# The first half of a convolution and attention kernel: steps without a loop, v and y written in place, three buffers of x, transposes in the convolution's banks, the products with v one step later

## The chip, the core and the metric

The kernel runs on one core of a Trainium2 chip. The metric is the device time of one execution in microseconds; the profile's times are microseconds from the first instruction to the last unless marked ns. TensorE multiplies and transposes, VectorE and ScalarE empty PSUM and do arithmetic, GpSimd works between SBUF tiles, SyncE issues the DMAs.

## The reference, cut to what matters

32 images of 16 x 16 tokens with 128 channels pass through three residual layers, all in float32.

```python
x = x + conv3x3_grouped(group_norm(x)) + bias        # 8 groups of 16 channels
t = layer_norm(tokens(x)); t1 = attention(t)         # 8 heads of 16, 64 landmarks (Nystrom)
#   q, k, v = split(layer_norm(t) @ w_qkv); landmarks are means over 4 tokens
#   attn1 = softmax(q kl^T); attn2 = softmax(ql kl^T); attn3 = softmax(ql k^T)
#   out = attn1 @ pinv(attn2) @ (attn3 @ v) + conv_33_along_tokens(v)
#   pinv: 6 iterations from attn2^T / (max row sum * max column sum), over all images
#   t = tokens(x) + t * omega + out @ w_out + b_out
t = t + net(layer_norm(t))                           # decode, 7 small layers, one-hot add
```

One number over all images, the scale of pinv, divides the work in two halves.

## The kernel before, in words

A unit is two images, 512 tokens in four tiles of 128; there are 16 units. The first half makes, unit by unit, the convolution, the norms, q, k, v, attn2, the softmax of attn3 and its product with v. It runs as a software pipeline of steps: step u works on attention of unit u (`back`), on the projections of unit u+1 (`proj`), on the convolution of unit u+2 (`conv_`) and on the group norm of unit u+3 (`front`), and on the column sums of unit u-1 (`sums`). `steps` (L381) runs -3 to 1 written out, then 2 to 11 as a loop of two steps a pass, then 12 to 15 written out. Every engine has its own `run` (L432 SyncE, L601 TensorE, L793 VectorE, L903 ScalarE, L995 GpSimd), executed in order; semaphores join them.

- SyncE: `load(u+3)` waits for `add_t` of unit u+1 (`since(eng, s_t, u, 2)`), then come the stores of q, v and y of unit u+1 and of attn2 (`a_dram`) of unit u, each behind its own wait. Ahead of all steps stand `toeplitz()` (the residual's band matrix, written to DRAM and read back) and `late_loads()`.
- x has two buffers by parity. Units 0 and 1 are loaded with the constants, unit 2 in step -1.
- VectorE writes v into a two-buffer `v_s` with a column of ones after each pair of heads, and SyncE copies it to `v_all`; GpSimd writes y into `y_s`, and SyncE copies it to `y_all`.
- TensorE's step (L601): `sim` of the first two head pairs, `column_sums`, `x_by_channel` (transposes of x, L468), five taps, `attn2_sim`, `group_mean`, `sim` of the other pairs, transposes of the normed tokens, four taps, q, `group_var`, v, k, `attn3_by_token` of image 0, `conv_by_token`, `attn3_by_token` of image 1, `attn3_v` (L585). The transposed attention of both images goes through two PSUM banks, `ring`, so the second image waits for ScalarE's copies of the first (`s_e3t`), and the next `sim` for its own.
- The residual (L639) runs behind all steps: for each of 8 heads four products of 128 x 128 by 512 columns.

The second half (from about 390 us) is written out group by group; it reads `v_all` in `add_res` (L1595) on GpSimd and `y_all` in `add_y` on VectorE.

Of the kernel before, what the change touches and what calls it, by code (L numbers as in the profile page):

```python
# [32 lines left out]
FRONT = 3  # L33
SG = LM + D
# [55 lines left out]
def build(nc, x, conv_w, conv_b, ln_g, ln_b, w_qkv, w_out, b_out, res_k, omega, ffn_w, ffn_b, out):  # L90
# [13 lines left out]
    with ctx:  # L104
# [14 lines left out]
        v_all = sb("v_all", [P, NU * UT, C])  # L119
# [41 lines left out]
        xs = sb("xs", [P, 2, UT, C], actx)  # L161
# [7 lines left out]
        v_s = sb("v_s", [P, 2, UT, PAIRS, VS], actx)  # L169
        y_s = sb("y_s", [P, 2, UT, C], actx)  # L170
# [34 lines left out]
        s_x = sems("x_loaded", 2)  # L205
# [7 lines left out]
        def load_x(eng, u, par):  # L213
            eng.dma_start(xs[:, par, :, :], x_v[bass.ds(u, 1)].rearrange("u p t c -> p (u t) c")).then_inc(s_x[par], 16)

        with nc.Block() as block:
            @block.sync
            def _(eng):
                load_x(eng, 0, 0)
                for dst, src in loads:  # L220
                    eng.dma_start(dst, src, allow_slow_non_contiguous=True).then_inc(s_w, 16)
                load_x(eng, 1, 1)
                eng.wait_ge(s_w, 16 * len(loads))

            @block.gpsimd
            def _(eng):
# [30 lines left out]
                eng.memset(v_s[:, :, :, :, 2 * D:VS], 1.0).then_inc(s_made, 1)  # L257
# [49 lines left out]
        ring = [bank[5], bank[6]]  # L307
        W_COLS = 2 * PAIRS * VS
# [18 lines left out]
        s_y = sem("y_stored")  # L327
# [12 lines left out]
        s_vst = sems("v_stored", 2)  # L340
        s_yst = sems("y_stored_by_unit", 2)
# [27 lines left out]
        v_by_image = v_all[:, :, :].rearrange("p (i b) c -> p i b c", b=2)  # L369
# [11 lines left out]
        def steps(eng, run):  # L381
# [5 lines left out]

            for s in range(-FRONT, 2):
                at(s)
            with eng.Fori(1, NU // 2 - 2, 1) as i:  # L390
                for par in range(2):
                    run(i * 2 + par, par, True, True, True, True, True)
            for s in range(NU - 4, NU):
                at(s)

        with nc.Block() as block:
            @block.sync
            def _(eng):
# [33 lines left out]
                def run(u, par, front, conv_, proj, back, sums):  # L432
                    if front and not (isinstance(u, int) and u + FRONT < 2):
                        load(u + FRONT, 1 - par)
                    if proj:
                        since(eng, s_qd, u + 1)
                        eng.dma_start(q_dram[bass.ds(u + 1, 1)].rearrange("u p c -> p (u c)"), qsb[:, 1 - par, :])\
                           .then_inc(s_qst[1 - par], 16)
                        since(eng, s_vd, u + 1)
                        eng.nop(nofuse=True)  # L440
# [1218 lines left out]
```

## Time and profile before

| | us |
|---|---|
| median of 3 runs (949.20, 952.15, 951.51) | 951.51 |
| the profiled execution | 955.19 |
| its span | 953.5 |
| TensorE busy, of the span | 811.6 (85%) |
| VectorE / ScalarE / GpSimd busy | 613.5 / 430.2 / 316.1 |
| mean granted clock of TensorE | 0.953 |

Busy time is an average over stages. The steps of the first half end at about 359 us, the residual at 389; what a change there is worth is read from TensorE's order in that stretch and from what it waits for.

### The profile page before, as it was taken

The numbers are of one execution on the slowest core, as the hardware profiler recorded it, in microseconds if no ns is written. First come the engines' busy times: TensorE is split into PE (matmuls) and PEld (weight loads), VectorE is DVE, ScalarE is ACT, GpSimd is POOL, SyncE is SP. The second block draws the span as 40 slices with busy tenths as digits, with TensorE's granted clock in tenths as the row PEclk, the third lists the DMA queues.
The fourth block names the chain that finished last, engine by engine and source line by source line (L and its number), as shares of the span: only waits on it lengthen the run. The fifth ranks groups of instructions, "written<-read, shape, count | busy, mean of one in ns | idle before, by whom it ended". The sixth has DMA issues, their size and how long they took to land.

```text
span 953.5 us, 34970 instructions
## 1 busy us (share of the span) xinstructions
PE 811.6 (85%) x14618; PEld 580.7 (61%) x14618; DVE 613.5 (64%) x2279; ACT 430.2 (45%) x937; POOL 316.1 (33%) x497
## 2 busy tenths in 40 slices
PE   3169888898899879799899899899999998998975
PEld 2045555555656554597767667767767768767552
DVE  3147686777777742478757666666667577487452
ACT  0024453455445451255445546545545545555433
POOL 1334454655655720200600701502403404206114
PEclk9679998999999979899999999999999999999987
DMA  4422232222322210201011010010010010010000
GB/s 136 106 56 57 58 82 74 67 55 76 89 55 69 78 57 1 67 1 47 3 29 41 3 46 25 4 46 25 2 47 25 2 46 25 2 47 3 23 2 22
DMA packets 86052, 40.54 MB, mean 43 GB/s; under 512 B 56748, under 2 KB 77740, under 8 KB 85932
## 3 DMA queue, kind: packets, MB, share of 16 engines
q1 hardware_dynamic: 85932, 38.80, 15.0%
q8 instruction: 92, 1.51, 0.7%
q14 instruction: 28, 0.23, 0.1%
HBM read 15.46 MB, written 15.21 MB: 32 GB/s over the span
## 4 chain that ended last, share of the span: by engine, by line
PE 40%; DVE 14%; POOL 2%; issue 1%; SPq 0%; ACT 0%; DVEq 0%; DMA 0%; POOLq 0%
PE psum L1163 19%; PE psum L1253 6%; PE psum L1202 4%; PE psum L1208 4%; PE psum L1219 2%; POOL o_t L1598 2%; DVE dt L1408 2%; PE psum L1249 1%; PE psum L1260 1%; DVE e L1436 1%; DVE mx L1435 1%; DVE bst L1455 1%; DVE st L1397 1%; DVE t L1452 1%; PE psum L1233 1%
## 5 line engine op out<-in xcount | busy, mean ns | idle before, releaser
L1163 PEld LDWEIGHTS psum<-dt,s2c 64*64 64x64 f32 x3072 | 114.1, 134 | 43.4 <-issue 43.3
L1163 PE MATMUL psum<-dt,s2c 64*64 64x80 f32 x3072 | 127.3, 233 | 15.0 <-DVE et L1410 15.0
L1315 ACT ACTIVATE s2c<-psum 128x256 f32<-128x256 f32 x192 | 73.8, 384 | 139.4 <-PE psum L1163 137.4
L1163 PE MATMUL psum<-st 64*64 64x80 f32 x3072 | 127.5, 235 | 2.0 <-DVE st L1426 1.4
L1163 PEld LDWEIGHTS psum<-st 64*64 64x64 f32 x3072 | 115.8, 137 | 18.0 <-issue 15.7
L1597 POOL TENSOR_TENSOR seen<-ones 128x1 f32<-128x1 f32 x16 | 3.1, 194 | 372.2 <-DVE o_t L1444 372.2
L1408 DVE SCALAR_TENSOR_TENSOR dt<-st,psum 128x256 f32<-128x256 f32 x192 | 79.2, 412 | 34.4 <-ACT s2c L1315 34.3
L1322 ACT ACTIVATE st<-psum 128x256 f32<-128x256 f32 x160 | 59.8, 384 | 54.0 <-PE psum L1163 52.3
L496 PE MATMUL psum<-pad,wconv 64*64 64x256 f32 x1152 | 78.1, 416 | 0.0
L1202 PE MATMUL psum<-klblk,b_q 128*128 128x512 f32 x128 | 68.2, 636 | 10.2 <-DVE e L1436 10.2
L891 ACT ACTIVATE e<-psum,nm 128x256 f32<-128x256 f32 x128 | 50.2, 475 | 56.6 <-DVE nm L753 56.2
L1426 DVE TENSOR_TENSOR st<-psum,et 128x64 f32<-128x64 f32 x160 | 32.9, 220 | 60.7 <-ACT st L1322 59.4
L496 PEld LDWEIGHTS psum<-pad,wconv 64*64 64x64 f32 x1152 | 44.5, 145 | 23.6 <-issue 11.5
L941 POOL TENSOR_TENSOR gr<-gve,mhalf 128x2 f32<-128x2 f32 x16 | 11.3, 709 | 128.4 <-DVE gve L693 128.4
L1606 POOL TENSOR_SCALAR xn<-t,bmv,brs 128x128 f32<-128x128 f32 x64 | 51.6, 816 | 1.5 <-issue 1.5
L1328 ACT ACTIVATE e<-e 128x512 f32<-128x512 f32 x64 | 40.1, 628 | 21.5 <-DVE e L1436 21.0
L1436 DVE TENSOR_TENSOR e<-psum,mx 128x512 f32<-128x512 f32 x64 | 44.3, 692 | 2.2
L753 DVE TENSOR_REDUCE nm<-psum 128x2 f32<-128x512 f32 x64 | 41.2, 685 | 5.6 <-PE psum L555 5.2
L1435 DVE TENSOR_REDUCE mx<-psum 128x8 f32<-128x512 f32 x64 | 43.6, 681 | 0.5 <-PE psum L1202 0.5
L468 PE MATMUL psum<-ident,xs 128*128 128x128 f32 x64 | 12.7, 332 | 35.7 <-DMA xs<-in_x 32.0
L1410 DVE TENSOR_TENSOR et<-psum,st 128x64 f32<-128x64 f32 x192 | 41.7, 217 | 0.0
L1409 DVE SCALAR_TENSOR_TENSOR dt<-st,psum 128x64 f32<-128x64 f32 x192 | 41.0, 214 | 0.0
(198 smaller groups left out, 1604.9 us busy)
## 6 DMA issues: line engine op xcount, KB each, us to landing
xs<-in_x SPq DMA_DIRECT2D x16, 256.0 KB, 3.6
q_dram<-qsb SPq DMA_DIRECT2D x16, 256.0 KB, 2.0
v_all<-v_s SPq DMA_DIRECT2D x16, 256.0 KB, 3.6
y_all<-y_s SPq DMA_DIRECT2D x16, 256.0 KB, 3.5
a_dram<-a_st SPq DMA_DIRECT2D x16, 256.0 KB, 3.4
aw<-a_dram SPq DMA_DIRECT2D x64, 64.0 KB, 2.4
b_q<-q_dram SPq DMA_DIRECT2D x16, 256.0 KB, 2.8
out<-fin SPq DMA_DIRECT2D x8, 512.0 KB, 3.3
```

Source lines behind the costliest of these rows:

```text
L496: ins = eng.matmul(ps_c[half][img * HALF_C:(img + 1) * HALF_C, 0:TOK], wconv[r, tap, r], pad[r, par, img, dy:dy + SIDE, dx:dx + SIDE], sta ...
L891: ins = eng.activation(e3[:, img, k, :], ring[b][:, img * TOK:(img + 1) * TOK], ACT.Exp, bias=nm3[:, 2 * k + img:2 * k + img + 1])
L1163: ins = eng.matmul(ps_p[q][r, i * SG:(i + 1) * SG], lhs[r, un, pr.start + i, 0:LM], rhs[r, un, pr.start + i, :], start=True, stop=True, sk ...
L1202: eng.matmul(ps_b[un][t % 2][:, :], b_q[:, un, t * P:(t + 1) * P], klblk[:, un, t // 2, :, :], start=True, stop=True).then_inc(s_sm[un], 1)
L1253: ins = eng.matmul(dst, fwm[:, n - 1, :], src[:, half, :], start=True, stop=True)
L1315: eng.activation(s2c[:, un, pr, :], src[:, :, 0:LM], ACT.Copy, scale=0.25).then_inc(s_s2, 1)
L1322: eng.activation(st[:, un, pr, 0:LM], src[:, :, 0:LM], ACT.Copy).then_inc(s_ec, 1)
L1408: eng.scalar_tensor_tensor(dt[:, un, pr, r], st[:, un, pr, r], 3.0, src[:, :, r], ALU.mult, ALU.add)
L1410: eng.tensor_tensor(et[:, un, pr, :], src[:, :, w], st[:, un, pr, w], ALU.add).then_inc(s_e, 1)
L1435: sim[un].done(eng.tensor_reduce(mx, src, AX.X, ALU.max))
L1436: eng.tensor_tensor(e1[:, un, t % 2, :].rearrange("p (h m) -> p h m", h=HEADS), src, mx.rearrange("p (h o) -> p h o", o=1).broadcast_to([P ...
L1606: eng.tensor_scalar(xn[:, un, t, :], t2[:, un, t, :], bmv[:, un, t, 0:1], brs[:, un, t:t + 1], ALU.subtract, ALU.mult)
```

## The change

The steps -3 to 15 are all written out. x has three buffers (unit u in buffer u mod 3): units 0 to 2 are loaded with the constants, and the load of u+3 waits for `add_t` of unit u. `v_all` gets the column of ones itself, 33 numbers for each pair of heads, and `copy_v` writes it directly in one instruction; `make_y` writes `y_all`. The stores of v and y on SyncE's queue go. `attn3_by_token` of the second image writes to the two banks of the convolution (`turned`), whose next taps wait for its copies. `attn3_v` of unit u-1 follows `column_sums` in step u; `keep_column_sums` and `copy_w` of VectorE follow it there. The residual's two products off the diagonal become 32 x 32.

```diff
+XB = 3
-        v_all = sb("v_all", [P, NU * UT, C])
+        v_all = sb("v_all", [P, NU * UT, PAIRS, VS])
...
+        turned = [bank[5], bank[6], bank[1], bank[2]]
...
-            for s in range(-FRONT, 2):
-                at(s)
-            with eng.Fori(1, NU // 2 - 2, 1) as i:
-                for par in range(2):
-                    run(i * 2 + par, par, True, True, True, True, True)
-            for s in range(NU - 4, NU):
+            for s in range(-FRONT, NU):
                 at(s)
...
-                load_x(eng, 1, 1)
+                for u in range(1, XB):
+                    load_x(eng, u)
...
-                def load(u, par):
-                    since(eng, s_t, u, 2)
-                    load_x(eng, u, par)
+                def load(u):
+                    since(eng, s_t, u, XB)
+                    load_x(eng, u)
...
                     if proj:
                         since(eng, s_qd, u + 1)
...
-                        since(eng, s_vd, u + 1)
-                        eng.nop(nofuse=True)
-                        eng.dma_start(v_all[:, bass.ds((u + 1) * UT, UT), :]...
-                        since(eng, s_y, u + 1)
-                        eng.nop(nofuse=True)
-                        eng.dma_start(y_all[:, bass.ds((u + 1) * UT, UT), :], y_s[:, 1 - par, :, :])...
...
                 def conv(u, par, tap):
                     if tap == 0:
+                        for k in range(2, 4):
+                            since(eng, s_e3t[k], u, 3)
...
-                            since(eng, s_e3t[2 + b], u, 1)
+                            since(eng, s_e3t[b], u, 1)
...
-                        if k >= 2:
-                            since(eng, s_e3t[k - 2], u)
+                        if k == 2:
+                            since(eng, s_cvt, min(u + 2, NU - 1) if isinstance(u, int) else u + 2)
                         for p in range(PAIRS):
-                            ins = eng.transpose(ring[tile][:, p * P:(p + 1) * P],
+                            ins = eng.transpose(turned[k][:, p * P:(p + 1) * P],
...
                 def attn3_v(u, par):
-                    since(eng, s_vd, u)
-                    since(eng, s_wd, u, 1)
-                    since(eng, s_csd, u, 1)
-                    front = u + FRONT
-                    since(eng, s_gve, min(front, NU - 1) if isinstance(u, int) else front)
...
                 def column_sums(u, par):
                     since(eng, s_a, u)
-                    since(eng, s_wd, u)
+                    since(eng, s_wd, u, 1)
+                    front = u + FRONT
+                    since(eng, s_gve, min(front, NU - 1) if isinstance(u, int) else front)
...
                     if sums:
                         column_sums(u - 1, 1 - par)
+                        attn3_v(u - 1, 1 - par)
...
                         attn3_by_token(u, 1)
-                        attn3_v(u, par)
...
-                        for b in range(2):
-                            ins = eng.matmul(res_bank(h, a)[:, :], toep[:, h, b, a * P:(a + 1) * P],
-                                             v_by_image[:, :, b, h * D:(h + 1) * D], start=(b == 0), stop=(b == 1))
+                        eng.matmul(res_bank(h, a)[:, :], toep[:, h, a, a * P:(a + 1) * P],
+                                   v_of_head(h, a), start=True, stop=False,
+                                   skip_group_check=True)
+
+                    low, high = slice(0, CT), slice(P - CT, P)
+                    for a, rows, cols in ((0, low, high), (1, high, low)):
+                        ins = eng.matmul(res_bank(h, a)[cols, :],
+                                         toep[rows, h, 1 - a, a * P + cols.start:a * P + cols.stop],
+                                         v_of_head(h, 1 - a, rows), start=False, stop=True,
+                                         skip_group_check=True)
...
                 steps(eng, run)
                 eng.wait_ge(s_toep, 16 * HEADS)
...
+                column_sums(NU - 1, (NU - 1) % 2)
+                attn3_v(NU - 1, (NU - 1) % 2)
                 for h in range(HEADS):
                     residual(h)
-                    if h == 1:
-                        column_sums(NU - 1, (NU - 1) % 2)
...
                 def copy_v(u, par):
                     since(eng, s_v, u)
-                    stored(eng, s_vst[par], u, par, 2)
-                    for t in range(UT):
-                        ins = eng.tensor_tensor(v_s[:, par, t, :, 0:2 * D],
...
+                    eng.tensor_tensor(v_all[:, u * UT:(u + 1) * UT, :, 0:2 * D],
...
                     if sums:
                         keep_column_sums(u - 1)
+                        copy_w(u - 1)
...
-                    if back:
-                        copy_w(u)
...
+                    o = o_t[:, un, :, :].rearrange("p t (k c) -> p t k c", k=PAIRS)
+                    u = g * 2 + un
+                    eng.tensor_tensor(o, o, v_all[:, u * UT:(u + 1) * UT, :, 0:2 * D], ALU.add).then_inc(s_on[un], 1)
```

## Rows read from the trace of the kernel before

**Rows 1.** Page, parts 2 and 5: granted clock in 40 slices; the transposes of x.

```profile
PEclk9679998999999979899999999999999999999987
...
L468 PE MATMUL psum<-ident,xs 128*128 128x128 f32 x64 | 12.7, 332 | 35.7 <-DMA xs<-in_x 32.0
```

**Rows 2.** Timeline of TensorE, opening: start, duration, instructions, idle before with its releaser.

```profile
50.58 1.12 PE L468 MATMUL psum<-ident,xs 128*128 128x128 f32 x4 [23.07 <-DMA xs<-in_x]
...
67.56 1.12 PE L468 MATMUL psum<-ident,xs 128*128 128x128 f32 x4 [3.83 <-DMA xs<-in_x]
```

**Rows 3.** Timeline of SyncE's queue, opening: start and duration of each issue.

```profile
47.55 0.41 SPq L214 DMA_DIRECT2D xs<-in_x  x1
59.81 0.37 SPq L437 DMA_DIRECT2D q_dram<-qsb  x1
```

**Rows 4.** Timeline of TensorE, one step of the loop.

```profile
205.28 0.66 PE L468 MATMUL psum<-ident,xs 128*128 128x128 f32 x4 [0.53 <-DMA xs<-in_x]
205.86 2.39 PE L496 MATMUL psum<-pad,wconv 64*64 64x256 f32 x40
...
212.90 1.12 PE L522 MATMUL psum<-nts,wqkv 128*128 128x512 f32 x2
...
220.23 1.29 PE L585 MATMUL psum<-v_s,e3t 128*32 128x33 f32 x128 [1.56 <-ACT e3t L901]
221.95 1.13 PE L555 MATMUL psum<-ksb,qpair 32*128 32x256 f32 x8 [0.43 <-issue]
...
223.52 0.65 PE L468 MATMUL psum<-ident,xs 128*128 128x128 f32 x4
```

**Rows 5.** Timeline of VectorE, the same step.

```profile
209.31 0.69 DVE L760 TENSOR_REDUCE mx<-psum 128x8 f32<-128x512 f32 x1 [1.20 <-PE psum L538]
...
214.95 0.69 DVE L724 TENSOR_REDUCE qsum<-qsb 128x128 f32<-128x512 f32 x1 [1.20 <-ACT qsb L879]
...
216.08 0.15 DVE L693 TENSOR_SCALAR gve<-psum 128x2 f32<-128x2 f32 x1
...
217.06 1.00 DVE L697 SCALAR_TENSOR_TENSOR gnb<-gms,gr 128x2 f32<-128x2 f32 x1
...
220.62 0.41 DVE L710 BATCH_NORM_AGGREGATE lmv<-lst 128x2 f32<-128x6 f32 x4
...
225.36 1.15 DVE L716 TENSOR_SCALAR nx<-ts,lmv,lsc 128x128 f32<-128x128 f32 x4
```

**Rows 6.** Timeline of GpSimd, the same step.

```profile
217.00 1.05 POOL L983 TENSOR_TENSOR a_st<-e,rr 128x512 f32<-128x512 f32 x1
...
224.42 0.20 POOL L956 TENSOR_TENSOR lsc<-lsc 128x4 f32<-128x4 f32 x1
```

**Rows 7.** Timeline of SyncE's queue in two steps of the loop.

```profile
201.60 0.59 SPq L214 DMA_DIRECT2D xs<-in_x  x1
...
219.04 0.70 SPq L449 DMA_DIRECT2D a_dram<-a_st  x1
```

**Rows 8.** Timeline of TensorE, the first step of the loop.

```profile
107.40 0.30 PE L595 MATMUL psum<-hind,a_st 128*32 128x2 f32 x14 [1.90 <-issue]
...
108.29 3.88 PE L496 MATMUL psum<-pad,wconv 64*64 64x256 f32 x40
```

**Rows 9.** Timeline of TensorE, the last steps and the residual.

```profile
296.52 0.66 PE L468 MATMUL psum<-ident,xs 128*128 128x128 f32 x4 [0.16 <-DMA xs<-in_x]
...
311.45 1.29 PE L585 MATMUL psum<-v_s,e3t 128*32 128x33 f32 x128 [1.55 <-ACT e3t L901]
...
327.53 1.29 PE L585 MATMUL psum<-v_s,e3t 128*32 128x33 f32 x128 [0.83 <-ACT e3t L901]
...
358.69 7.13 PE L645 MATMUL psum<-v_all,toep 128*128 128x512 f32 x16
...
381.58 7.13 PE L645 MATMUL psum<-v_all,toep 128*128 128x512 f32 x16
```

**Rows 10.** Instructions of line 1598: count, ns min/median/max, first and last start.

```profile
L1598 POOL TENSOR_TENSOR o_t<-o_t,v_all x16: 1262/1272/1280, 456.7 to 921.6; 128x512 f32<-128x512 f32 x16
```

More of the change, by code:

```diff
@@ L367, in build, with v_of_head @@
         s_c5 = sem("dve_landmark_steps")
-        v_by_image = v_all[:, :, :].rearrange("p (i b) c -> p i b c", b=2)
+        def v_of_head(h, b, rows=slice(0, P)):
+            c = (h % 2) * D
+            return v_all[rows, :, h // 2, c:c + D].rearrange("p (i b) c -> p i b c", b=2)[:, :, b, :]
         def res_bank(h, a):
@@ L432, in run @@
                 def run(u, par, front, conv_, proj, back, sums):
-                    if front and not (isinstance(u, int) and u + FRONT < 2):
-                        load(u + FRONT, 1 - par)
+                    if front and u + FRONT >= XB:
+                        load(u + FRONT)
                     if proj:
                         since(eng, s_qd, u + 1)
-                        eng.dma_start(q_dram[bass.ds(u + 1, 1)].rearrange("u p c -> p (u c)"), qsb[:, 1 - par, :])\
-                           .then_inc(s_qst[1 - par], 16)
-                        since(eng, s_vd, u + 1)
-                        eng.nop(nofuse=True)
-                        eng.dma_start(v_all[:, bass.ds((u + 1) * UT, UT), :].rearrange("p t (k c) -> p (t k) c", k=PAIRS),
-                                      v_s[:, 1 - par, :, :, 0:2 * D].rearrange("p t k c -> p (t k) c"))\
-                           .then_inc(s_vst[1 - par], 16)
-                        since(eng, s_y, u + 1)
-                        eng.nop(nofuse=True)
-                        eng.dma_start(y_all[:, bass.ds((u + 1) * UT, UT), :], y_s[:, 1 - par, :, :])                           .then_inc(s_yst[1 - par], 16)
+                        eng.dma_start(q_dram[u + 1], qsb[:, 1 - par, :]).then_inc(s_qst[1 - par], 16)
                     if back:
@@ L464, in x_by_channel @@
                 def x_by_channel(u, par):
-                    stored(eng, s_x[par], u, par)
+                    eng.wait_ge(s_x[u % XB], 16 * (u // XB) + 16)
                     since(eng, s_pad, u, 1)
                     for t in range(UT):
-                        ins = eng.transpose(ps_x[:, t * P:(t + 1) * P], xs[:, par, t, :], ident[:, :])
+                        ins = eng.transpose(ps_x[:, t * P:(t + 1) * P], xs[:, u % XB, t, :], ident[:, :])
                     ins.then_inc(s_xt, 1)
@@ L585, in attn3_v @@
                                     ins = eng.matmul(ps_w[j * CT:(j + 1) * CT, o:o + VS], e3t[:, img, tile, c:c + CT],
-                                                     v_s[:, par, 2 * img + tile, p, :],
+                                                     v_all[:, u * UT + 2 * img + tile, p, :],
                                                      start=(tile == 0), stop=(tile == 1), skip_group_check=True)
@@ L658, in _ @@
                 eng.wait_ge(s_toep, 16 * HEADS)
-                for par in range(2):
-                    eng.wait_ge(s_vst[par], 16 * NU // 2)
+                column_sums(NU - 1, (NU - 1) % 2)
+                attn3_v(NU - 1, (NU - 1) % 2)
                 for h in range(HEADS):
                     residual(h)
-                    if h == 1:
-                        column_sums(NU - 1, (NU - 1) % 2)
                     if h == 5:
@@ L846, in _ @@
                 steps(eng, run)
+                keep_column_sums(NU - 1)
+                copy_w(NU - 1)
                 for h in range(HEADS):
                     copy_residual(h)
-                    if h == 1:
-                        keep_column_sums(NU - 1)
                     if h == 3:
@@ L978, in norm_attn2 @@
                     stored(eng, s_ast[par], u, par, 2)
-                    if isinstance(u, int) and u > 1:
-                        since(eng, s_cs, u, 2)
-                    elif not isinstance(u, int):
-                        since(eng, s_cs, u, 2)
+                    since(eng, s_cs, u, 2)
                     eng.tensor_tensor(a_st[:, par, :, :], e2[:, :, :], rr2[:, :].rearrange("p (n o) -> p n o", o=1)
```

48 lines of the change are left out of this document (18 added, 30 removed).

## The prediction

> **What bounds the kernel now.** I read the page first, then TensorE's timeline of the first half, then the timelines of the other engines over one step of it. The costliest idle time of TensorE in the first half is ahead of the transposes of x: they waited 32.0 us for the load of x in all [rows 1]. Two waits make most of it: 23.07 us in the opening and 3.83 us one step later [rows 2]. SyncE's queue shows why. x of unit 2 was issued only at 47.55, because the loads for the residual matrix and the late weights stood ahead of it on the queue [rows 3].
>
> In a steady step TensorE sets the pace. From one transpose of x to the next lie 18.24 us, of which 1.56 are a wait for ScalarE's copy of the last attention tile ahead of `attn3_v`, and 0.43 are "issue" at the loop's back edge [rows 4]. That leaves 18.24 - 1.56 - 0.43 = 16.25 us of work in TensorE's order. VectorE, GpSimd and SyncE are read to see which of them would become late if TensorE ran at 16.25 [rows 5 to 7]. After longer idle stretches TensorE also pays in clock: behind 1.90 us of idleness five taps of the convolution took 3.88 us where they usually take 2.39 [rows 4, 8], and the slices whose granted clock is 6 to 8 tenths hold such stretches, in part at the lower level of 1.2 GHz [rows 1].
>
> **The opening.** x of unit 2 is now loaded with the constants and so no longer behind the residual matrix. The 23.07 us wait goes. What is late next is x of unit 3. It is issued in step 0, behind the late weights and the store of q of step -1. The late weights end at 47.55 whatever TensorE does; the store of q costs 0.37 us to issue [rows 3]. The loads of x took 47.55 to 50.58 = 3.03 us to TensorE's start, and in a steady step 201.60 to 205.28 = 3.68, with other transfers beside it [rows 2, 4, 7]. I take 3.35, between the two: 47.55 + 0.37 + 0.05 + 3.35 = 51.3 in place of 67.56. Step -1 doesn't spoil this: before it took 67.56 - 50.58 - 3.83 = 13.2 us [rows 2], and it starts near 28, when the old wait began, so it ends well before 51. Gain 16.2 (15.9 to 16.6).
>
> **One steady step.** `attn3_v` is moved behind the next step's first products, so the 1.56 us wait is covered by `sim` and `column_sums`; without the loop the 0.43 goes. Three cycles then compete for the period.
>
> TensorE alone: 16.25.
>
> VectorE's cycle: from the reduction of q to the end of the token moments 214.95 to 221.03 = 6.08; GpSimd's chain to the token scale 221.03 to 224.62 = 3.59; `norm_tokens` 1.15; from the attn2 maximum to the next reduction of q 209.31 to 214.95 = 5.64 [rows 5, 6]. Sum 16.46. `copy_w` moves within VectorE's queue from behind the token moments to behind the first maxima, ahead of `channel_moments` and `norm_tokens`; both wait for others there and it fits into GpSimd's 3.59. `copy_v` becomes one instruction; I cost that at nothing, because the following `gnb` starts at 217.06 and ends with GpSimd's `a_st` at 218.05 [rows 5, 6], and `a_st` doesn't move.
>
> The load of x: SyncE's queue still has it behind the store of `a_st`. With the stores of v and y gone, nothing else stands between. Transposes of x to q: 205.28 to 212.90 = 7.62 [rows 4]; q to its reduction 2.05; reduction to the end of `gve` 1.28; to the end of `a_st` 1.82 [rows 5, 6]; issue of the store 0.70 with hand-overs, taken as 0.9 (0.7 to 1.1); landing of x 3.35 (3.03 to 3.68) [rows 2, 7]. Sum 17.0 (16.5 to 17.55). This is the longest of the three, so I forecast 17.0, with TensorE still waiting some 0.75 us a step for x. The third buffer takes away the wait for the addition of t, not the place in the queue.
>
> The Trainium skill bears on one term of it. "DMA: Bandwidth & Descriptors", section "Anatomy of one DMA — SWDGE (gpsimd) path", fits 2.0 us and the bytes at 436 GB/s: an estimate of 2.6 us for 256 KB on the path it measured. By that the period would be TensorE's 16.25; the rows on this queue, 3.03 and 3.68, disagree.
>
> From x of unit 3 to x of unit 15 lie twelve periods: before 296.52 - 67.56 = 228.96 [rows 2, 9]. After, 12 x 17.0, plus 2.0 for the first of them, which again starts on a cold TensorE (3.88 - 2.39 = 1.5 on the taps, and about 0.5 on the transposes [rows 4, 8]): 206. Gain 23.0. Some 7 of these are stretches like that of rows 8 in steps 1 to 5, which I take to be gone with the loop and the long waits.
>
> **The end of the steps.** From x of unit 15 to the first residual product before: 358.69 - 296.52 = 62.17 [rows 9]. The waits ahead of `attn3_v` go in steps 12, 13 and 14: 1.55 + 0.83 + 0.83 = 3.2, step 14 taken like step 13 [rows 9]. In the last two steps, which have no convolution, `attn3_v` (1.29 [rows 4]) can also fill other waits; that is worth 0 to 2.8. I take 1.8: gain 5.0 (3.2 to 6).
>
> **Residual.** Two heads took 7.13, so one took 3.5 with four wide products [rows 9]. Two of the four become 32 x 32 products on opposite corners, of the same 512 columns. The nearest row is the convolution, whose 20 quarter-array products of 256 columns (two records each) took 2.39, 0.12 each [rows 4], while one wide product of 512 columns takes 7.13 / 8 = 0.89: half the columns should take 0.45 on a whole array, so four ran beside each other. If the two small ones overlap, a head takes 2.65 instead of 3.5; if they don't, nothing is gained. I take the first, with a little lost: gain 6.5 (0 to 6.9).
>
> Against this speaks the Trainium skill, "TensorEngine Tiling (Array Packing)", section "Key Properties": changing the tiling mode drains TensorE, which would happen twice a head. No figure of it is needed: in the steady step transposes on the whole array are followed by quarter-array taps 0.58 us after they start [rows 4], which leaves no visible drain. At 0.1 us a change, an estimate from that row, the gain would be 4.9.
>
> **Second half.** Only the addition of v on GpSimd changes, whose operand now has a gap after each 32 numbers. It takes 1.27 us, 16 times [rows 10]. The same engine's `a_st`, with a repeated operand, takes 1.05 [rows 6]. Cost taken as 0 (-3 to +3).
>
> **Sum.** 16.2 + 23.0 + 5.0 + 6.5 = 50.7 us. The profiled execution took 955.19 (span 953.5 and 1.7 around it), so it would be 904.5; the median of the three runs, 951.51, is 3.7 lower, so I forecast 901.
>
> **The rivals.** (1) *TensorE sets the pace*: x lands early enough, period 16.25 to 16.5. For it: the sums differ by little, and fewer transfers share the engines. Against: both landings seen. Gain 12 x 0.75 = 9 more: 892. This is also what the Trainium skill's fit of 2.6 us, named above, would make of it. Chance 0.22. (2) *The step keeps more than 17.5 us*: x lands at 3.7 or later, VectorE's cycle (16.46, nearly no slack) and the load push each other, or cold stretches as in rows 8 come back. At the old 18.24 it is 12 x 1.24 = 15 less: 916. Chance 0.2. (3) *Code fetch*, on the other side: the straight code holds all steps once, and TensorE waits for it as at 107.40, 1.90 us, with the cold taps behind it 3.4 us an event [rows 8]. The gain is gone at 50.7 / 3.4 = 15 events, one a step; with two in each of 16 steps it is 901 + 32 x 3.4 = 1010. Against it: steps 12 and 13 are straight code already and show no such idle row, the wait ahead of `attn3_v` apart [rows 9]. Chance 0.03. The forecast's own case, period 16.5 to 17.5, gets 0.55, with a range of its own of 894 to 909.
>
> **How the numbers follow.** The range reaches from rival 1 with the residual and the end of the steps at their best, 892 - 2 - 2 = 888, to rival 2 at 916. About 0.3% (2.9 us) is what a measurement can tell from no change: all cases but rival 3 are far below it. Faster 0.96, same 0.01, slower 0.03.
>
> **What would show it.** Right: the transposes of unit 2 near 28 us and of unit 3 near 51; no wait ahead of `attn3_v`; transposes of x every 17 us, still with a wait for the load of under 1 us; residual heads 2.7 us apart. Wrong: "issue" rows of over 1 us on TensorE in the steps; convolutions of 3.8 us; a wait of VectorE's maxima that moves from step to step; a residual of 3.5 us a head; a slower `o_t` on GpSimd.

## The result and the profile after

The changed kernel took 919.72 us (median of four executions, 915.81 to 922.03), the kernel before 951.83 (949.2 to 953.96) on the same chip: ratio 0.962, 95% interval 0.958 to 0.966. On the median of 951.51 that the forecast was made against, the ratio gives 915.5. The profiled execution took 919.08 with a span of 917.3, 36.2 less than the 953.5 before; the stages below are compared in these two. In all ratios of this document, executions more than 1.5% longer than the fastest of the same kernel are left out, which concerns only two of the four of e4_attn3_end, the profiled one among them.

| stage, us | before | after | gained | forecast |
|---|---|---|---|---|
| start to the transposes of x of unit 3 | 67.56 | 54.09 | 13.5 | 16.2 |
| on to x of unit 15, twelve steps | 228.96 | 215.05 | 13.9 | 23.0 |
| on to the first residual product | 62.17 | 60.88 | 1.3 | 5.0 |
| on to pinv's first product | 35.43 | 31.13 | 4.3 | 6.5 |
| on to the end | 559.38 | 556.15 | 3.2 | 0 |

TensorE's timeline after, opening (start, duration, instructions, idle before with its releaser), against [rows 2]:

```profile
29.00 0.63 PE L453 MATMUL psum<-ident,xs 128*128 128x128 f32 x4 [0.96 <-ACT pad L845]
...
54.09 1.11 PE L453 MATMUL psum<-ident,xs 128*128 128x128 f32 x4 [9.69 <-DMA xs<-in_x]
55.13 3.98 PE L483 MATMUL psum<-pad,wconv 64*64 64x256 f32 x40
```

SyncE's queue after, opening, against [rows 3]:

```profile
20.79 10.76 SPq L408 DMA_DIRECT2D band<-in_res_k  x8
...
49.81 0.34 SPq L425 DMA_DIRECT2D fbc<-in_ffn_b  x1
50.19 0.37 SPq L433 DMA_DIRECT2D q_dram<-qsb  x1
50.60 0.43 SPq L213 DMA_DIRECT2D xs<-in_x  x1
```

The 23.07 us wait for x of unit 2 is gone. What is late next is unit 3, as the prediction said, but SyncE gets to its load at 50.60: the scatter of `res_k` took 10.76 us to issue. Before, it took this:

```profile
20.26 8.66 SPq L412 DMA_DIRECT2D band<-in_res_k  x8
```

Two steps of the changed kernel on TensorE, against [rows 4]. The first begins with the transposes of x at 126.93, the last row begins the step after the ones shown:

```profile
123.13 1.27 PE L567 MATMUL psum<-v_all,e3t 128*32 128x33 f32 x126 [0.33 <-ACT e3t L886]
126.67 0.32 PE L567 MATMUL psum<-v_all,e3t 128*32 128x33 f32 x2 [2.28 <-issue]
126.93 1.12 PE L453 MATMUL psum<-ident,xs 128*128 128x128 f32 x4
127.97 3.40 PE L483 MATMUL psum<-pad,wconv 64*64 64x256 f32 x40
...
144.66 0.66 PE L453 MATMUL psum<-ident,xs 128*128 128x128 f32 x4
145.24 2.39 PE L483 MATMUL psum<-pad,wconv 64*64 64x256 f32 x40
...
155.35 1.13 PE L519 MATMUL psum<-nts,wqkv 128*128 128x512 f32 x2 [0.68 <-ACT qsb L864]
...
160.62 1.29 PE L567 MATMUL psum<-v_all,e3t 128*32 128x33 f32 x128 [0.32 <-ACT e3t L886]
161.83 0.66 PE L453 MATMUL psum<-ident,xs 128*128 128x128 f32 x4
```

No transposes of x wait here. The 1.56 us ahead of `attn3_v` have shrunk to 0.32. In their place stand a stop of 2.28 us near the end of `attn3_v`, in which TensorE waits for nothing that the profile shows, with taps of 3.40 us behind it, and a wait of 0.68 for ScalarE's copy of q (`qsb`) ahead of k.

The same over the twelve steps, by groups of TensorE's instructions (busy time, mean ns, idle before and its releasers): the changed kernel from 54.2 to 269.2, where 9.69 of the 10.7 are the opening's wait,

```profile
L483 PE MATMUL psum<-pad,wconv 64*64 64x256 f32 x864 | 57.6, 401 | 2.1 <-issue 2.1
...
L567 PE MATMUL psum<-v_all,e3t 128*32 128x33 f32 x1536 | 16.6, 198 | 8.8 <-issue 4.8 <-ACT e3t L886 3.9
...
L519 PE MATMUL psum<-nts,wqkv 128*128 128x512 f32 x24 | 13.0, 623 | 2.6 <-ACT qsb L864 2.4
...
L453 PE MATMUL psum<-ident,xs 128*128 128x128 f32 x49 | 9.6, 323 | 10.7 <-DMA xs<-in_x 10.7
```

and the kernel before from 67.7 to 296.6, where 3.83 of the 8.9 are the opening's:

```profile
L496 PE MATMUL psum<-pad,wconv 64*64 64x256 f32 x864 | 57.2, 409 | 0.0
L555 PE MATMUL psum<-ksb,qpair 32*128 32x256 f32 x192 | 27.2, 398 | 2.2 <-issue 2.2
...
L585 PE MATMUL psum<-v_s,e3t 128*32 128x33 f32 x1536 | 15.5, 197 | 18.7 <-ACT e3t L901 18.7
...
L468 PE MATMUL psum<-ident,xs 128*128 128x128 f32 x49 | 9.1, 311 | 9.1 <-DMA xs<-in_x 8.9
...
L595 PE MATMUL psum<-hind,a_st 128*32 128x2 f32 x384 | 5.4, 173 | 2.0 <-issue 1.9
```

The wait for the attention tile fell from 18.7 to 3.9, that for x from 5.1 to 1.0. Against it "issue" rose from 4.1 to 6.9 and a wait of 2.4 for q's copy is new. The convolution took 57.2 and then 57.6 us, so on the whole nothing was won back there: its cold first taps (3.78, 3.88 and 4.55 us before; 3.98, 3.40 and 3.40 after; 2.39 when warm) cost 1.4 us less, and the stops that split other taps cost about as much. Sum: 14.8 + 4.1 - 2.8 - 2.4 = 13.7, of 13.9 measured; beside it 1.8 us of smaller waits went, and TensorE was busy 1.5 us longer.

VectorE after, the stretch of 150 us, and GpSimd beside it, against [rows 5, 6]:

```profile
138.05 0.69 DVE L713 TENSOR_REDUCE qsum<-qsb 128x128 f32<-128x512 f32 x1 [1.32 <-ACT qsb L864]
...
150.21 0.16 DVE L676 TENSOR_TENSOR gdev<-gmv,gms 128x2 f32<-128x2 f32 x1
150.40 1.19 DVE L677 TENSOR_TENSOR gsq<-gdev 128x2 f32<-128x2 f32 x1
...
155.33 0.69 DVE L713 TENSOR_REDUCE qsum<-qsb 128x128 f32<-128x512 f32 x1 [1.32 <-ACT qsb L864]
...
157.44 1.00 DVE L686 SCALAR_TENSOR_TENSOR gnb<-gms,gr 128x2 f32<-128x2 f32 x1 [0.22 <-POOL gr L926]
```

```profile
150.30 1.28 POOL L956 TENSOR_TENSOR y_all<-y_all,bo 128x512 f32<-128x512 f32 x1
...
157.38 1.05 POOL L963 TENSOR_TENSOR a_st<-e,rr 128x512 f32<-128x512 f32 x1
```

An operation on two columns takes 1.19 us while GpSimd adds `bo` to y beside it; `gnb` takes 1.00 beside `a_st`, as it did before. In the kernel before, neither `gdev` nor `gsq` ever took more than 0.163; now one of the two takes 0.42 to 1.21 in seven of the twelve steps.

The residual and the addition of v in the second half, against [rows 9, 10]: TensorE's timeline, and the durations of line 1580 (ns, min/median/max):

```profile
330.02 1.98 PE L628 MATMUL psum<-v_all,toep 128*128 128x512 f32 x4
331.94 1.05 PE L634 MATMUL psum<-v_all,toep 32*32 32x512 f32 x4
332.92 1.98 PE L628 MATMUL psum<-v_all,toep 128*128 128x512 f32 x4
...
335.81 2.08 PE L628 MATMUL psum<-v_all,toep 128*128 128x512 f32 x4
...
338.85 2.08 PE L628 MATMUL psum<-v_all,toep 128*128 128x512 f32 x4
```

```profile
L1580 POOL TENSOR_TENSOR o_t<-o_t,v_all x16: 1171/1181/1189, 423.8 to 886.1; 128x512 f32<-128x512 f32 x16
```

### The profile page after: what moved, and what is told of

Same layout as the page of the kernel before. It is cut to its first block, busy times and chain, and to the rows that moved or that the text cites. A ratio compares the mean times of both kernels' runs of the same rounds, so it can differ in the third digit from the quotient of the medians.

```text
span 917.3 us, 34269 instructions
## 1 busy us (share of the span) xinstructions
PE 805.5 (88%) x14618; PEld 572.6 (62%) x14618; DVE 612.0 (67%) x2231; ACT 429.9 (47%) x937; POOL 313.9 (34%) x497
## 3 DMA queue, kind: packets, MB, share of 16 engines
q8 instruction: 111, 1.82, 0.9%
## 4 chain that ended last, share of the span: by engine, by line
PE 39%; DVE 16%; POOL 2%; issue 2%; SPq 0%; ACT 0%; DVEq 0%; DMA 0%; POOLq 0%
PE psum L1143 18%; PE psum L1233 7%; PE psum L1182 4%; PE psum L1188 3%; POOL o_t L1580 2%; PE psum L1199 2%; DVE dt L1388 2%; DVE e L1416 2%; PE psum L1229 1%; PE psum L1240 1%; DVE mx L1415 1%; DVE bst L1435 1%; DVE st L1377 1%; DVE t L1432 1%; PE psum L1213 1%
## 5 line engine op out<-in xcount | busy, mean ns | idle before, releaser
L1143 PEld LDWEIGHTS psum<-st 64*64 64x64 f32 x3072 | 114.3, 135 | 18.6 <-issue 16.4
L1406 DVE TENSOR_TENSOR st<-psum,et 128x64 f32<-128x64 f32 x160 | 32.7, 218 | 59.6 <-ACT st L1302 55.7
L876 ACT ACTIVATE e<-psum,nm 128x256 f32<-128x256 f32 x128 | 50.2, 475 | 30.5 <-DVE nm L740 29.8
L483 PEld LDWEIGHTS psum<-pad,wconv 64*64 64x64 f32 x1152 | 45.1, 144 | 26.0 <-issue 14.2
L882 ACT ACTIVATE e<-e 128x512 f32<-128x512 f32 x16 | 10.1, 630 | 85.9 <-DVE e L749 85.9
L1308 ACT ACTIVATE e<-e 128x512 f32<-128x512 f32 x64 | 40.1, 628 | 21.6 <-DVE e L1416 21.1
```

The lines of the kernel that those rows point to most:

```text
L483: ins = eng.matmul(ps_c[half][img * HALF_C:(img + 1) * HALF_C, 0:TOK], wconv[r, tap, r], pad[r, par, img, dy:dy + SIDE, dx:dx + SIDE], sta ...
L876: ins = eng.activation(e3[:, img, k, :], ring[b][:, img * TOK:(img + 1) * TOK], ACT.Exp, bias=nm3[:, 2 * k + img:2 * k + img + 1])
L1143: ins = eng.matmul(ps_p[q][r, i * SG:(i + 1) * SG], lhs[r, un, pr.start + i, 0:LM], rhs[r, un, pr.start + i, :], start=True, stop=True, sk ...
```

## The experiments

The theory was that the nine us missing in the steps are TensorE's stops for code and a cycle through VectorE that the new order made longer. Its rivals were that the load of x holds the steps, as the prediction had it, that the stops come from the dense order of the products whatever the code, and that they are code queued behind the data of x.

Each kernel is the changed kernel with one edit, or several where that is said. Ratios are to the kernel before, run beside it on the same chip; the kernels ran on several chips, so it is the ratios that are compared. The last four columns are of each kernel's profile: transposes of x of unit 3, the twelve steps, from the first residual product to pinv's first, and all "issue" idleness of TensorE in the first half with its number of stops.

| kernel | median us | ratio (95%) | x(3) | 12 steps | residual | issue |
|---|---|---|---|---|---|---|
| changed | 919.72 | 0.962 (0.958 to 0.966) | 54.09 | 215.1 | 31.1 | 8.1, 9 |
| e1_loop | 927.27 | 0.972 (0.969 to 0.976) | 55.77 | 215.8 | 30.4 | 6.0, 3 |
| e1_straight | 929.63 | 0.975 (0.970 to 0.980) | 56.07 | 219.6 | 30.4 | 14.2, 11 |
| e2_ahead | 910.08 | 0.954 (0.950 to 0.957) | 42.95 | 217.2 | 32.6 | 10.1, 10 |
| e3_psum | 910.85 | 0.955 (0.951 to 0.961) | 52.77 | 206.6 | 31.3 | 8.1, 8 |
| e4_attn3_end | 951.86 | 0.987 (0.979 to 0.995) | 53.79 | 248.1 | 31.1 | 12.1, 8 |
| e5_wide_residual | 925.20 | 0.968 (0.964 to 0.971) | 53.06 | 216.3 | 36.0 | 10.6, 10 |
| e6_one_ring | 942.83 | 0.988 (0.984 to 0.993) | 52.94 | 236.1 | 31.1 | 10.9, 10 |
| e7_two_x | 932.37 | 0.978 (0.974 to 0.983) | 67.86 | 216.6 | 31.1 | 5.7, 7 |
| e8_loop_psum | 916.56 | 0.960 (0.956 to 0.964) | 57.02 | 207.3 | 30.5 | 7.2, 3 |
| e9_psum_ahead | 902.65 | 0.945 (0.941 to 0.950) | 41.99 | 209.0 | 31.3 | 11.7, 9 |
| e10_no_x_in_steps | 904.43 | 0.944 (0.941 to 0.948) | 44.96 | 209.3 | 31.2 | 10.3, 9 |
| e11_loop_ahead | 904.50 | 0.945 (0.942 to 0.947) | 42.44 | 206.9 | 32.7 | 5.8, 3 |

**e1_loop and e1_straight: is it the code?** Both store v and y through SyncE again and load x twice, once for TensorE and once for VectorE, so that the steps can stand in a loop; they differ in nothing but the loop, which the diff shows.

```diff
-            for s in range(-FRONT, NU):
-                at(s)
+            for s in range(-FRONT, 2):
+                at(s)
+            with eng.Fori(1, NU // 2 - 2, 1) as i:
+                for par in range(2):
+                    run(i * 2 + par, par, True, True, True, True, True)
+            for s in range(NU - 4, NU):
+                at(s)
```

> The changed kernel with steps 2 to 11 as a loop of two steps again. So that a loop is possible, x is loaded into two buffers for the transposes and a second time into two buffers for the addition of t, and v and y are stored by SyncE again, behind the loads of x, so that no load of x is late for it. Theory A, code fetch: TensorE's idle rows marked issue inside attn3_v and the convolution (7.2 us in the steps, with about 3 us of cold clock behind them in the changed kernel) are waits for code that the straight text has to fetch and the loop has at hand. Then they are gone in the loop but for its entry and about 0.4 us at each of 4 back edges, and it is 5 to 10 us faster than e1_straight, near 912. Rival B: they come from the dense order of attn3_v, column sums and taps, whatever the code; then the same rows stand in the loop, and with the back edges it is 2 us slower than e1_straight.

> The same as e1_loop with all steps written out: the partner for it. Theory A: issue rows of 5 to 9 us in the steps, as in the changed kernel, and a time within 3 us of the changed kernel's 920. Rival B: no difference to e1_loop beyond 2 us.

The stops follow the code. In the straight kernel there are eleven, 14.2 us; in e1_loop there are three, one of 0.89 us in the first pass of the loop, one of 3.50 behind it and one at the end of the last step, and none in the passes between. The kept traces also have the packets of the instruction queue. Every stop counted in the table ends 1.1 to 1.7 us after one of them has landed: in e1_loop one lands at 269.85 and TensorE goes on at 271.33, and between 113.94 and 268.89, inside the loop, not one is fetched.

```profile
271.33 0.34 PE L605 MATMUL psum<-v_s,e3t 128*32 128x33 f32 x9 [3.50 <-issue]
```

But the twelve steps gain only 3.8 us by the loop, and the whole kernel 2.4 us (927.27 against 929.63, with ratios whose intervals overlap) where 5 to 10 were expected. By groups of TensorE's instructions, 92 to 268 us of e1_loop:

```profile
L605 PE MATMUL psum<-v_s,e3t 128*32 128x33 f32 x1276 | 14.5, 198 | 3.2 <-ACT e3t L928 3.2
L557 PE MATMUL psum<-nts,wqkv 128*128 128x512 f32 x20 | 11.3, 645 | 6.2 <-ACT qsb L906 6.1
L491 PE MATMUL psum<-ident,xs 128*128 128x128 f32 x40 | 6.6, 286 | 2.6 <-DMA xs<-in_x 2.5
```

Where TensorE doesn't stop for code, k waits for q's copy, 0.6 us a step. So there is a second limit close behind the first.

**e2_ahead: is it the load of x?** x goes straight into the buffer of y, units 0 to 5 with the constants and the others six ahead.

```diff
-                for u in range(1, XB):
+                for u in range(1, 6):
                     load_x(eng, u)
...
+                    if u >= 0 and u + 6 < NU:
+                        load_x(eng, u + 6)
```

> The changed kernel with x loaded straight into y's place, units 0 to 5 with the constants and the others six units ahead: no load of x is ever late and none stands behind attn2's store. Theory of the prediction (the load's place in the queue sets the period at 17.0): the 9.7 us wait of the opening goes, the step falls from 17.9 to 16.5 on average, 920 to about 893. Rival: in the steps only 1.0 us of TensorE's idle time waits for x, and the copies of q and of the attention tiles by ScalarE (6.9 us) and the issue rows stay: only the opening is gained, 12 us with its cold taps, 908.

The transposes of unit 3 came 11.1 us earlier and no transposes of x waited in the steps, and still the twelve steps took 217.2 us. The chain of the load was not the longest.

**e3_psum: is it VectorE beside GpSimd?** `gdev` and `gnb` read the group means from PSUM, where TensorE left them, and no longer from their copy in SBUF.

```diff
-   eng.tensor_tensor(gdev[:, :], gmv[:, :, 0], gms[:, :], ALU.subtract)
+   eng.tensor_tensor(gdev[:, :], gmv[:, :, 0], ps_w[:, GM_COL:GM_COL + 2], ALU.subtract)
-   eng.scalar_tensor_tensor(gnb[:, :], gms[:, :], -1.0, gr[:, :], ALU.mult, ALU.mult)
+   eng.scalar_tensor_tensor(gnb[:, :], ps_w[:, GM_COL:GM_COL + 2], -1.0, gr[:, :], ALU.mult, ALU.mult)
```

> The changed kernel with two small VectorE operations (the deviation from the group mean, the group shift) reading the group mean from PSUM in place of its copy in SBUF; the column sums wait for the shift. Theory: these two operations take 0.65 and 1.00 us in place of 0.16 because they run beside GpSimd's addition for y and its a_st with both operands in SBUF, and that delay is what makes the copy of q late (TensorE's waits for q's copy 3.0 us, for the attention copies 3.9 us in the steps). With one operand in PSUM they take 0.16, and 3 to 7 us are gained: 914 to 917. Rival: the delay has slack, or the operations are as slow with PSUM: no change, 919 to 921.

VectorE of e3_psum, one step:

```profile
134.50 0.15 DVE L682 TENSOR_SCALAR gve<-psum 128x2 f32<-128x2 f32 x1
...
135.48 0.16 DVE L686 SCALAR_TENSOR_TENSOR gnb<-psum,gr 128x2 f32<-128x2 f32 x1 [0.22 <-POOL gr L926]
...
145.38 0.16 DVE L676 TENSOR_TENSOR gdev<-gmv,psum 128x2 f32<-128x2 f32 x1
145.57 0.56 DVE L677 TENSOR_TENSOR gsq<-gdev 128x2 f32<-128x2 f32 x1
```

`gnb` fell from 1.00 to 0.16, and `gdev` is 0.16 at each of its 16 times; `gsq`, whose operands both stay in SBUF, still takes 0.56 where GpSimd adds beside it. The waits for q's copy went, and the twelve steps took 8.5 us less: behind the first of them, 16.0 to 16.5 us where no stop falls into the step and 17.6 to 18.5 where one or two do. Waits for x came up in their place, 3.2 us in nine steps. The Trainium skill, "GPSIMD Engine Reference", section "Specifications", says that GpSimd and VectorE share SBUF interfaces and contend when VectorE's instruction has two SBUF inputs; the trace agrees, 1.00 us against 0.16 for the same instruction.

**e4_attn3_end and e6_one_ring: the two edits around the attention tile.** e4 puts `attn3_v` at the end of its own step; e6 sends the second image's transposes through `ring` again.

```diff
 # e4
                         column_sums(u - 1, 1 - par)
-                        attn3_v(u - 1, 1 - par)
...
                         attn3_by_token(u, 1)
+                        attn3_v(u, par)
 # e6
-        turned = [bank[5], bank[6], bank[1], bank[2]]
+        turned = [bank[5], bank[6], bank[5], bank[6]]
```

> One part undone: attn3_v stands at the end of its own step again, with copy_w behind the token moments; everything else is as in the changed kernel. Theory (the prediction's): TensorE waits there for ScalarE's copy of the last attention tile, 1.56 us a step before the change, so 14 steps grow by 1.0 to 1.5 us and the kernel takes 14 to 21 us more than the changed one, 934 to 941. Rival: the place of attn3_v is worth nothing, because a step is held by the cycle over VectorE (attn2's maximum to the copy of q) and the wait only moves: less than 5 us more, 920 to 925.

> One part undone: the transposes of the second image go through the same two PSUM banks as those of the first again, so the next step's first products wait for ScalarE's copies out of these banks; everything else is as in the changed kernel. Theory: that wait is the old one of 1.5 to 1.75 us at a new place, and behind it TensorE's clock falls as it did with attn3_v at the end of its step, so the kernel takes 18 to 35 us more than the changed one, 938 to 955. Rival: the products that were moved behind the first ones cover it and the wait is under 0.5 us, so this is 919 to 925.

Undoing either costs 24 to 25 us by the ratios (0.987 and 0.988 against 0.962), two thirds of what the change brought and more than the 14 to 21 that were expected of e4. The price of e4 is the less certain: its four executions lie between 938.6 and 956.6, and the interval of its ratio allows 16 to 32 us. In e6 the first product of a step waits for what `attn3_v` waited for before:

```profile
108.57 1.25 PE L540 MATMUL psum<-ksb,qpair 32*128 32x256 f32 x8 [1.71 <-ACT e3t L884]
...
110.19 1.97 PE L565 MATMUL psum<-v_all,e3t 128*32 128x33 f32 x128
112.09 1.01 PE L453 MATMUL psum<-ident,xs 128*128 128x128 f32 x4
```

Over its twelve steps that is 19.7 us in place of 3.9, and behind it, in the step shown, `attn3_v` takes 1.97 where it took 1.29 and the transposes 1.01 where they took 0.66; the granted clock from 110 to 113 us is 0.52, near the lower level of 1.2 GHz. Of e4's row in the table and of its profile only the wait is used here, 1.75 us ahead of `attn3_v`, 21.0 in the twelve steps.

**e5_wide_residual.**

```diff
-                    for a, rows, cols in ((0, low, high), (1, high, low)):
-                        ins = eng.matmul(res_bank(h, a)[cols, :],
...
+                        for b in range(2):
+                            ins = eng.matmul(res_bank(h, a)[:, :], toep[:, h, b, a * P:(a + 1) * P],
+                                             v_of_head(h, b), start=(b == 0), stop=(b == 1))
```

> One part undone: the residual's off-diagonal products are 128 x 128 again, four wide products a head. The trace of the changed kernel shows the residual stage 4.3 us shorter than before (35.4 to 31.1). Theory: the small products alone did that, so this takes 4 to 5 us more than the changed kernel, 924 to 925, and the stage is 35 us long. Rival: the stage gained because column_sums and its copies left it; then the small products gain under 1 us and this is 920 to 921.

The stage is 36.0 us long, 4.9 more; the ratio says 5. The small products alone did it.

**e7_two_x.** `XB = 2`, one line.

> One part undone: x has two buffers, so unit 2 is loaded in step -1, behind the residual matrix and the late weights, and each later load waits for the addition of t of the unit two before. Theory: only the opening loses, x of unit 3 transposes at 66 to 68 instead of 54, and the kernel takes 12 to 14 us more than the changed one, 931 to 934. Rival: the third buffer also hides the landing in the steps, and each of 12 loses another 0.7 to 1.5 us: 940 to 952.

TensorE's timeline of e7_two_x:

```profile
51.64 1.12 PE L453 MATMUL psum<-ident,xs 128*128 128x128 f32 x4 [24.95 <-DMA xs<-in_x]
...
67.86 1.12 PE L453 MATMUL psum<-ident,xs 128*128 128x128 f32 x4 [2.87 <-DMA xs<-in_x]
```

The two old waits are back, 15 us by the ratio, and the steps took 216.6, only 1.5 more. The wait for x is back in them too, 7.7 us in ten steps where the changed kernel has 1.0:

```profile
122.39 0.66 PE L453 MATMUL psum<-ident,xs 128*128 128x128 f32 x4 [0.80 <-DMA xs<-in_x]
```

But the wait for q's copy is down from 2.4 to 0.2 and the stops from 6.9 to 4.2. So the third buffer does take the wait for x out of the steps, but that brings little there, because the other two limits come in its place.

**e9_psum_ahead, e10_no_x_in_steps: together, and what makes TensorE stop.** e9 has the edits of e2 and e3. e10 also issues all loads of x ahead of the steps:

```diff
                 n_late = late_loads()
+                for u in range(6, NU):
+                    load_x(eng, u)
                 steps(eng, run)
...
-                    if u >= 0 and u + 6 < NU:
-                        load_x(eng, u + 6)
```

> Two runs put together: VectorE's group-norm operations read the means from PSUM (that alone took the kernel to 910.9), and x goes straight into the buffer of y, units 0 to 5 with the constants and the others six units ahead (that alone took it to 910.1). Theory: the first gains in the steps and the second in the opening, so they add up, 900 to 903. Rival: the steps have one more limit that both only reach (TensorE's issue stalls), so the sum is at best half: 905 to 908.

> As the two together, but all loads of x are issued ahead of the steps, behind the late weights, so that in the steps only the stores of q and of attn2 move data beside the code. Theory: TensorE's issue stalls are code whose packets stand behind the data of x and attn2 on the DMA rings; without x the issue rows of the first half fall from about 8 us to under 4, and the kernel takes 2 to 6 us less than the two together. Rival: the stalls come at a fixed stretch of code, whatever else moves: the issue rows stay at 6 to 10 us and the time within 2 us of the two together.

The two gains add up. The theory about the data ahead of the code fell: without x in the steps the stops stayed, 10.3 us against 11.7, and the time too. By groups, TensorE in the twelve steps of e10_no_x_in_steps:

```profile
L481 PE MATMUL psum<-pad,wconv 64*64 64x256 f32 x864 | 56.4, 394 | 2.1 <-issue 2.1
L565 PE MATMUL psum<-v_all,e3t 128*32 128x33 f32 x1536 | 16.8, 199 | 6.2 <-issue 6.2
```

The stops come at fixed distances in the code. Counted in the trace, TensorE executes 626, 624, 251, 375, 626, 251, 626 and 501 products, each with its weight load, from one stop to the next in the changed kernel, and 626, 624, 626, 251, 375, 251, 626 and 501 in e10: all within two of a multiple of 125. The page after counts

```profile
q8 instruction: 111, 1.82, 0.9%
```

111 packets of code, 1.82 MB, so 16.4 KB each; before there were 92. An estimate from these rows: 125 products with their weight loads fill one packet, at 131 bytes a pair, and a stop is TensorE at the border of one that isn't there yet, as the landings above say. Why some borders stop it and others don't stays open; of the nine stops in the changed kernel six stand in `attn3_v` and three in the taps. The Trainium skill, "Runtime: NRT & Kernel Launch", section "Instruction fetch mechanics", has code come in blocks of 16 KiB, with which these distances agree; it also says that the fetch is hidden, and here the measurement says otherwise, 14.2 us of stops in straight code against 6.0 with the loop. That kernels prefer full unrolling, as it says too, these runs neither show nor refute: e1_straight and e1_loop are not told apart by their times, nor are e9 without a loop and e11 with one.

**e8_loop_psum and e11_loop_ahead.** e8 is e1_loop with the means from PSUM. e11 adds to it a place for x of units 2 and 3 loaded with the constants, the later loads for the transposes one step earlier, and the gap in `v_all`.

```diff
+                for k in range(2):
+                    eng.dma_start(xp[:, k, :, :], x_v[2 + k]).then_inc(s_xp[k], 16)
...
-                    if front and not (isinstance(u, int) and u + FRONT < 3):
-                        load(u + FRONT, 1 - par)
+                    if not isinstance(u, int) or 0 <= u < NU - 4:
+                        load(u + 4, par)
```

> The loop of two steps (which alone gave 927.3, steps of 17.7 us with no issue stall inside the loop but 0.7 us of waiting for q's copy in each) with VectorE's group-norm operations reading the means from PSUM. Theory: the two limits of a step are TensorE's code fetch, which the loop takes away, and VectorE beside GpSimd, which the reading from PSUM takes away; with both gone the steps in the loop are 16.4 to 16.9 us, and the kernel takes 8 to 14 us less than the loop alone, 913 to 919. Rival: the loop's wait for q's copy has another cause (its extra transfers), the steps stay at 17.4 or more and the time within 4 us of the loop alone.

> All findings put together: the loop of two steps with the means read from PSUM; x of units 2 and 3 in buffers of their own, loaded with the constants, and every later x for the transposes issued one step earlier; v_all keeps the gap of one number behind each 32, which made the additions of v on GpSimd shorter. Theory, worked out from the loop with the means from PSUM (profiled: x of unit 3 at 57.0, 207.3 us from x of unit 3 to x of unit 15 with 7.4 us of waiting for x in it, end 916.0): x of unit 3 at 42 to 45, 12 to 15 us earlier; 5 to 7 us less in the twelve steps; 3 us less in the second half; together 20 to 25 us less, 892 to 897. Rival: the loads ahead collide with the loop's other stores and the steps keep their 17 us, or the late stores of y and v hold the queue: 900 to 905, no better than the straight kernel with both changes (902.7).

With both limits gone, the steps in e8's loop take 16.5 to 17.1 us, and what is left is a wait for x, 6.8 us in nine of them: the cycle that the prediction had priced at 17.0. e11 takes that away, and TensorE waits for q's copy again. TensorE's timeline of e8_loop_psum, then of e11_loop_ahead:

```profile
143.59 0.66 PE L491 MATMUL psum<-ident,xs 128*128 128x128 f32 x4 [0.76 <-DMA xs<-in_x]
...
160.38 0.66 PE L491 MATMUL psum<-ident,xs 128*128 128x128 f32 x4 [0.91 <-DMA xs<-in_x]
```

```profile
139.30 1.13 PE L565 MATMUL psum<-nts,wqkv 128*128 128x512 f32 x2 [0.46 <-ACT qsb L919]
...
156.01 1.12 PE L565 MATMUL psum<-nts,wqkv 128*128 128x512 f32 x2 [0.63 <-ACT qsb L919]
```

The steps in e11's loop take 16.5 to 16.9 us, hardly less: its rival was right, and e11 is no better than e9, which needs no loop. e9 takes 16 us less than the changed kernel (0.945 against 0.962).

## Why the prediction was right or wrong

The sign was right and every term but the last was too large: 50.7 us were forecast and 36.2 came. The measured 919.72 lies above the range's end of 916; by the ratio, against the median that the forecast was made on, it is 915.5, just inside, where rival 2 stood with its chance of 0.2. The forecast's own case, a period of 16.5 to 17.5, did not happen; the period was 215.05 / 12 = 17.9, and of the reasons given for rival 2 it was VectorE's cycle that came. Part of this is luck: 3.2 us came from the second half, which had been put at nothing.

- **Opening, 16.2 forecast, 13.5 measured.** What is late next was named rightly, and the landing, 54.09 - 50.60 = 3.49, lay within its bounds. The step that failed is "The late weights end at 47.55 whatever TensorE does": the queue came to the residual matrix 0.5 us later, behind one more load of x, and took 2.1 us more for the same eight scatters, and the last late weight was out at 50.15. The third load of x is not what slowed the scatters, as they took 10.63 us in e7 too, which lacks it; what did stays open.
- **Steps, 23.0 forecast, 13.9 measured.** This is the term that was mis-sized. The wait ahead of `attn3_v` went as worked out (18.7 to 3.9). Three steps of the working failed. First, the load of x is not "the longest of the three" cycles: it was waited for 1.0 us in twelve steps, not 9, and taking its place in the queue away altogether (e2) did not shorten the twelve. Its own size was about right: with the other two limits gone, the steps in e8's loop, whose queue also carries the stores of v and y and a second load of x, take 16.5 to 17.1, with 0.6 to 0.9 of waiting for x. Second, VectorE's cycle was added up from the durations of before, 16.46. In the new order `gdev` and `gsq` fall beside GpSimd's addition of y, where they take up to 0.70 and 1.21. Where `gsq` does, the reductions of q lie 17.3 us apart (138.05 to 155.33), and this cycle became the one that k waits for. With the short operations of e3 the twelve steps take 8.5 us less; `gnb`, which e3 shortens too, took 1.00 before the change as well and stood in the 16.46, so not all of the 8.5 is the error of that sum. Third, the stops for code, rival 3 with a chance of 0.03 as a loss of everything, came at about half a stop a step, 6.9 us with colder taps behind two of them, and the evidence brought against them, two straight steps without a stop, was too short a look: in straight code the distance between stops is up to five packets. The 7 us of stretches like that of rows 8, counted as won, were not won: the convolution took 57.2 and then 57.6.
- **What the wait's removal rests on.** The prediction put it down to moving `attn3_v`. e4 and e6 show that it takes that edit and the transposes in the convolution's banks together; undoing one gives back some 24 us. In e6 the twelve steps grew by 21.0, of which 15.8 are the wait itself; behind it TensorE runs some of its work at the lower clock.
- **End of the steps, 5.0 forecast, 1.3 measured.** The waits ahead of `attn3_v` fell by 3.3 there, but those for VectorE and ScalarE rose by 1.1, two stops for code took 1.3, and the last unit's column sums, 0.4, came in from the residual. That `attn3_v` would fill the waits of the last two steps is the step that failed: TensorE still waits 7.1 us there for VectorE and ScalarE.
- **Residual, 6.5 forecast, 4.3 measured** (4.9 by e5, whose wide products took 29.2 us where those of before took 28.3; 0.4 of the 4.3 are the column sums that left). A head takes 2.90 to 3.04, not 2.65: the two small products do run beside each other, as in the forecast, but a pair with the changes around it takes 1.05 us instead of 0.89, and the wide ones 0.99 to 1.04 each. The rule of the Trainium skill that stood against the forecast, that a change of tiling mode drains TensorE ("TensorEngine Tiling (Array Packing)", "Key Properties"), agrees with this: 0.25 to 0.39 us a head over three wide products' 2.65, for two changes, though no run separates the change from other causes. The prediction read "no visible drain" from the transposes and taps of rows 4, and its estimate with 0.1 us a change, a gain of 4.9, was the better one.
- **Second half, 0 forecast, 3.2 gained.** The addition of v takes 1.18 in place of 1.27, 16 times 0.09 = 1.5 us of it. The kernels that have no gap in `v_all`, e1 and e8, took 560 us there, e11, which has it, 557.7. The rest of the 3.2 wasn't traced.

Rival 1, TensorE at 16.25 to 16.5, is nearly what e3 shows in the steps without a stop, 16.0 to 16.5.

## What to carry to other kernels

When one wait is taken out of a pipelined step, add up the next cycles with the durations that the new neighbours will give, not the old ones: an operation of two columns went from 0.16 to over 1 us because the reordering put it beside another engine's addition. A loop that is written out can have a price in code fetch: look for idle rows without a releaser at equal distances in the instruction count, and for packets of the instruction queue that land just before they end. Here such stops took 6 to 14 us of the first half in straight code and 6 to 7 with the loop, and the one pair of kernels that differs in the loop alone differs by 2.4 us of 930: the other limits take up what one of them gives. And price edits that empty the same buffer together: undone singly, each of two cost about two thirds of the whole gain.

## What the runs showed of the hardware that was not expected

- TensorE stops for code in straight code at multiples of about 125 products with weight loads, for 0.3 to 3.7 us, each time until 1.1 to 1.7 us after a packet of code has landed; in a loop of two steps it stops in the first pass only (e1, e8, e11). Taking a 256 KB load out of every step changed nothing (e10).
- A VectorE operation of 128x2 with its operands in SBUF takes 0.16 us alone and 0.4 to 1.2 beside a GpSimd addition; with one operand in PSUM it took 0.16 there too (e3).
- GpSimd adds an operand of 512 numbers with a gap after each 32 in 1.18 us, and one without gaps in 1.27.
